# A software-pipelined macaron transformer block: own orders for the first and last steps, x loaded first, and shared banks for the attention output

### What is the reference?

```python
x = x + 0.5 * ffn(layernorm(x), w_gate, w_up, w_down)        # ffn1, weights int32 / 127
x = x + block(layernorm(x), ...)
x = x + 0.5 * ffn(layernorm(x), w_gate, w_up, w_down)        # ffn2

def ffn(x, g, u, d):   return (silu(x @ g.T) * (x @ u.T)) @ d.T         # hidden size 384

def block(x, ...):
    h = layernorm(x) * norm1_w + norm1_b
    Q, K, V = h @ wq.T, h @ wk.T, h @ wv.T                   # Q and K turned by rope
    attn_out = softmax(Q @ K.T / sqrt(8) + mask) @ V
    x = x + (attn_out @ wo.T) * ls1
    h2 = layernorm(x) * norm2_w + norm2_b
    return x + (gelu(h2 @ w1.T + b1) @ w2.T + b2) * ls2      # 512 hidden features
```

### What does the change do?

Every engine's walk becomes three lists: a first one that names pairs outright and covers what were the steps 0 to 4, the repeated list for ten steps (5 to 14), and a last one that counts pairs back from the end. All repeated lists are new too. The attention output gets a bank from the table like any other part, and there are now four such banks (`D0` to `D3`) in place of three and `bo`; the number of banks is the same. The first x is the first transfer, with the weight loads behind it. Clearing and weight preparation become entries of the lists, each with a semaphore of its own. A small exponential is computed on ScalarE before anything else.

```diff
+STEPS_GIVEN = 5
+PE_FIRST = (
+    (0, "lnT", "ffn1"), (0, "gate", "ffn1", 0), (0, "up", "ffn1", 0), (0, "gate", "ffn1", 1), (0, "up", "ffn1", 1),
+    (0, "gate", "ffn1", 2), (0, "up", "ffn1", 2), (0, "down", "ffn1"), (0, "lnT", "attn"), (1, "lnT", "ffn1"), (0, "qk", 0),
+    (1, "gate", "ffn1", 0), (1, "up", "ffn1", 0), (1, "gate", "ffn1", 1), (1, "up", "ffn1", 1), (1, "gate", "ffn1", 2),
+    (1, "up", "ffn1", 2), (0, "qk", 1), (1, "down", "ffn1"), (0, "v"), (0, "max", 0, 0), (0, "max", 0, 1),
...
 PE_ORDER = (
-    (2, "max", 0, 0), (5, "up", "ffn2", 2), (1, "down", "ffn1"), (2, "v"), (4, "lnT", "gelu"), (2, "max", 0, 1),
-    (3, "pv", 0), (2, "max", 1, 0), (5, "down", "ffn2"), (4, "w1", 0), (4, "w1", 1), (4, "w1", 2), (4, "w1", 3),
...
+    (2, "qk", 1), (3, "main", 1, 1), (1, "down", "ffn1"), (4, "lnT", "gelu"), (5, "down", "ffn2"), (2, "max", 0, 0),
+    (3, "pv", 0), (2, "max", 0, 1), (4, "w1", 0), (4, "w1", 1), (4, "w1", 2), (4, "w1", 3), (1, "lnT", "attn"),
...
+PE_LAST = (
...
+    (2, "w1", 2), (2, "w1", 3), (2, "w2"), (1, "pv", 0), (1, "pv", 1), (2, "lnT", "ffn2"), (1, "wo"),
+    (2, "gate", "ffn2", 0), (2, "up", "ffn2", 0), (2, "gate", "ffn2", 1), (2, "gate", "ffn2", 2), (2, "up", "ffn2", 1),
+    (2, "up", "ffn2", 2), (1, "lnT", "gelu"), (2, "down", "ffn2"), (1, "w1", 0), (1, "w1", 1), (1, "w1", 2), (1, "w1", 3),
+    (1, "w2"), (1, "lnT", "ffn2"), (1, "gate", "ffn2", 0), (1, "gate", "ffn2", 1), (1, "up", "ffn2", 0),
+    (1, "up", "ffn2", 1), (1, "gate", "ffn2", 2), (1, "up", "ffn2", 2), (1, "down", "ffn2"),
+)
+VE_FIRST = (
+    (0, "stat", "ffn1"), (0, "prep", "dequant"), (0, "prep", "ffn"), (0, "lo", "ffn1"), (0, "prep", "down"),
...
+SC_FIRST = (
+    (0, "prep", "table"), (0, "lnx", "ffn1"), (0, "lnh", "ffn1"), (0, "tanh", "ffn1", 0), (0, "tanh", "ffn1", 1),
...
+POOL_FIRST = (
+    (0, "prep", "nparts", 1), (0, "rs", "ffn1"), (0, "rs", "attn"), (1, "rs", "ffn1"), (0, "prep", "vblk", 0),
...
 BANK = {
...
+    ("qk", 1): "D0", ("main", 1, 1): "X", ("down", "ffn1"): "D3", ("lnT", "gelu"): "D2", ("down", "ffn2"): "D0",
+    ("max", 0, 0): "X", ("pv", 0): "D1", ("max", 0, 1): "X", ("w1", 0): "D3", ("w1", 1): "D0", ("w1", 2): "D2",
...
+def program(first, order, last):
+
+    yield from first
+    for k in range(STEPS_GIVEN, PAIRS - 1):
+        for lag, *part in order:
+            if 0 <= k - lag < PAIRS:
+                yield k - lag, *part
+    for back, *part in last:
+        yield PAIRS - back, *part
+
+
+def bank_users():
+
+    user, before = {}, {}
+    for pair, *part in program(PE_FIRST, PE_ORDER, PE_LAST):
+        part = tuple(part)
+        before[pair, part] = user.get(BANK[part])
+        user[BANK[part]] = part, pair
+    return before
...
+            sp.dma_start(x_in[0][:], x_view[0]).then_inc(x_loaded.sem, 16)
             for tile, name in FFN_LOADS:
                 sp.dma_start(tile, a[name]).then_inc(ffn_loaded.sem, 16)
...
-            pool.memset(mhalf[:], -0.5)
-            for n in range(2):
-                pool.memset(vblk[n][:], 0.0).then_inc(blocks_set.sem, 1)
-                pool.memset(nparts[n][:], 0.0).then_inc(blocks_set.sem, 1)
-            pool.wait_ge(blocks_set.sem, 4)
...
+                if name == "prep" and w == "nparts":
+                    pool.memset(nparts[c][:], 0.0).then_inc(nparts_set[c].sem, 1)
+                elif name == "prep" and w == "vblk":
+                    pool.memset(vblk[c][:], 0.0).then_inc(vblk_set[c].sem, 1)
...
+                if name == "prep":
+                    sc.wait_ge(mhalf_set.sem, 1)
+                    sc.activation(warm[:], mhalf[:], ACT.Exp)
...
                 elif name == "norm":
+                    bo = bd[BANK["pv", w]]
+                    ve.wait_ge(ot_done.sem, ot_done.of(i, w))
                     ve.wait_ge(pv_done.sem, pv_done.of(i, w + 1))
```

More of the change, by code:

```diff
@@ L72 @@
 ADDS = tuple(len(unit) for unit in SUMS)
-PE_ORDER = (
-    (2, "max", 0, 0), (5, "up", "ffn2", 2), (1, "down", "ffn1"), (2, "v"), (4, "lnT", "gelu"), (2, "max", 0, 1),
-    (3, "pv", 0), (2, "max", 1, 0), (5, "down", "ffn2"), (4, "w1", 0), (4, "w1", 1), (4, "w1", 2), (4, "w1", 3),
-    (1, "lnT", "attn"), (2, "max", 1, 1), (4, "w2"), (2, "nmT", 0), (1, "qk", 0), (0, "lnT", "ffn1"), (2, "main", 0, 0),
[4 rows of a table removed]
+STEPS_GIVEN = 5
+PE_FIRST = (
[4 rows of a table added]
+    (1, "lnT", "attn"), (0, "max", 1, 0), (2, "lnT", "ffn1"), (0, "nmT", 0), (0, "max", 1, 1), (2, "gate", "ffn1", 0),
+    (2, "gate", "ffn1", 1), (1, "qk", 0), (0, "main", 0, 0), (0, "nmT", 1), (2, "up", "ffn1", 0), (2, "gate", "ffn1", 2),
+    (0, "main", 0, 1), (2, "up", "ffn1", 1), (2, "up", "ffn1", 2), (0, "main", 1, 0), (1, "qk", 1), (2, "down", "ffn1"),
+    (0, "main", 1, 1), (1, "v"), (1, "max", 0, 0), (0, "pv", 0), (1, "max", 0, 1), (2, "lnT", "attn"), (1, "max", 1, 0),
+    (1, "nmT", 0), (3, "lnT", "ffn1"), (2, "qk", 0), (1, "max", 1, 1), (3, "gate", "ffn1", 0), (3, "gate", "ffn1", 1),
+    (3, "up", "ffn1", 0), (1, "main", 0, 0), (0, "pv", 1), (1, "main", 0, 1), (3, "up", "ffn1", 1), (0, "wo"),
+    (1, "nmT", 1), (3, "gate", "ffn1", 2), (1, "main", 1, 0), (2, "qk", 1), (2, "v"), (3, "up", "ffn1", 2),
+    (1, "main", 1, 1), (3, "down", "ffn1"), (0, "lnT", "gelu"), (1, "pv", 0), (2, "max", 0, 0), (0, "w1", 0), (0, "w1", 1),
+    (0, "w1", 2), (2, "max", 0, 1), (0, "w1", 3), (3, "lnT", "attn"), (2, "max", 1, 0), (0, "w2"), (4, "lnT", "ffn1"),
[4 rows of a table added]
+)
@@ new lines @@
+PE_ORDER = (
+    (2, "qk", 1), (3, "main", 1, 1), (1, "down", "ffn1"), (4, "lnT", "gelu"), (5, "down", "ffn2"), (2, "max", 0, 0),
+    (3, "pv", 0), (2, "max", 0, 1), (4, "w1", 0), (4, "w1", 1), (4, "w1", 2), (4, "w1", 3), (1, "lnT", "attn"),
+    (2, "max", 1, 0), (4, "w2"), (2, "nmT", 0), (0, "lnT", "ffn1"), (2, "main", 0, 0), (1, "qk", 0), (0, "gate", "ffn1", 0),
[4 rows of a table added]
+)
+PE_LAST = (
+    (3, "qk", 1), (4, "main", 1, 1), (5, "lnT", "gelu"), (2, "down", "ffn1"), (6, "down", "ffn2"), (5, "w1", 0),
+    (3, "max", 0, 0), (4, "pv", 0), (3, "max", 0, 1), (5, "w1", 1), (5, "w1", 2), (5, "w1", 3), (3, "max", 1, 0),
+    (2, "lnT", "attn"), (5, "w2"), (1, "lnT", "ffn1"), (3, "nmT", 0), (3, "max", 1, 1), (1, "gate", "ffn1", 0),
[4 rows of a table added]
+    (1, "down", "ffn1"), (4, "lnT", "gelu"), (5, "down", "ffn2"), (2, "max", 0, 0), (3, "pv", 0), (2, "max", 0, 1),
[4 rows of a table added]
+    (4, "down", "ffn2"), (3, "lnT", "gelu"), (1, "max", 0, 0), (2, "pv", 0), (1, "max", 0, 1), (3, "w1", 0), (3, "w1", 1),
+    (3, "w1", 2), (3, "w1", 3), (1, "max", 1, 0), (3, "w2"), (1, "nmT", 0), (1, "max", 1, 1), (2, "pv", 1),
+    (1, "main", 0, 0), (3, "lnT", "ffn2"), (2, "wo"), (1, "nmT", 1), (1, "main", 0, 1), (3, "gate", "ffn2", 0),
+    (3, "up", "ffn2", 0), (3, "gate", "ffn2", 1), (3, "up", "ffn2", 1), (1, "main", 1, 0), (3, "up", "ffn2", 2),
+    (2, "lnT", "gelu"), (3, "gate", "ffn2", 2), (1, "main", 1, 1), (3, "down", "ffn2"), (2, "w1", 0), (2, "w1", 1),
[5 rows of a table added]
+)
@@ new lines @@
+VE_FIRST = (
+    (0, "stat", "ffn1"), (0, "prep", "dequant"), (0, "prep", "ffn"), (0, "lo", "ffn1"), (0, "prep", "down"),
+    (0, "sg", "ffn1", 0), (0, "mul", "ffn1", 0), (0, "sg", "ffn1", 1), (0, "mul", "ffn1", 1), (0, "sg", "ffn1", 2),
+    (0, "mul", "ffn1", 2), (1, "stat", "ffn1"), (0, "res", "ffn1"), (0, "stat", "attn"), (0, "prep", "qk"),
[5 rows of a table added]
+    (3, "stat", "ffn1"), (2, "stat", "attn"), (1, "mx", 0, 0), (0, "prep", "w1"), (1, "mx", 0, 1), (0, "norm", 0),
+    (1, "mx", 1, 0), (3, "lo", "ffn1"), (1, "mx", 1, 1), (3, "sg", "ffn1", 0), (2, "rot", 0), (3, "sg", "ffn1", 1),
+    (3, "mul", "ffn1", 0), (0, "norm", 1), (3, "mul", "ffn1", 1), (0, "u2"), (0, "stat", "gelu"), (3, "sg", "ffn1", 2),
+    (3, "mul", "ffn1", 2), (4, "stat", "ffn1"), (2, "rot", 1), (3, "res", "ffn1"), (3, "stat", "attn"), (2, "mx", 0, 0),
+    (2, "mx", 0, 1), (1, "norm", 0), (2, "mx", 1, 0), (0, "x2"), (4, "lo", "ffn1"), (2, "mx", 1, 1), (4, "sg", "ffn1", 0),
+    (0, "stat", "ffn2"), (4, "sg", "ffn1", 1), (4, "mul", "ffn1", 0), (3, "rot", 0), (1, "norm", 1),
@@ L83 @@
 )
 VE_ORDER = (
[6 rows of a table removed]
+    (1, "mul", "ffn1", 1), (5, "lo", "ffn2"), (4, "u2"), (4, "stat", "gelu"), (5, "sg", "ffn2", 0), (1, "sg", "ffn1", 2),
+    (5, "mul", "ffn2", 0), (1, "mul", "ffn1", 2), (5, "sg", "ffn2", 1), (5, "mul", "ffn2", 1), (5, "sg", "ffn2", 2),
+    (2, "rot", 1), (5, "mul", "ffn2", 2), (0, "stat", "ffn1"), (1, "res", "ffn1"), (1, "stat", "attn"), (2, "mx", 0, 0),
+    (5, "res", "ffn2"), (2, "mx", 0, 1), (3, "norm", 0), (2, "mx", 1, 0), (4, "x2"), (0, "lo", "ffn1"), (4, "stat", "ffn2"),
@@ new lines @@
+    (1, "rot", 0), (0, "sg", "ffn1", 0), (0, "mul", "ffn1", 0), (2, "mx", 1, 1), (0, "sg", "ffn1", 1), (3, "norm", 1),
+)
+VE_LAST = (
+    (2, "mul", "ffn1", 1), (6, "lo", "ffn2"), (5, "u2"), (5, "stat", "gelu"), (2, "sg", "ffn1", 2), (6, "sg", "ffn2", 0),
```

(216 more changed lines are left out.)

7 lines of the change are left out of this document (3 added, 4 removed), and 69 rows, old and new, of tables (BANK, PE_FIRST, PE_LAST, PE_ORDER).

### Where does the old version spend its time?

The page is one execution under the profiler, slowest core; times in us unless marked ns, Lnnn a source line. Parts: engine busy times, 40 slices in busy tenths (PEclk is TensorE's granted clock), DMA queues, the critical chain, the costliest instruction groups (busy, mean ns, idle before and its releaser), DMA issues.

```text
span 791.7 us, 26721 instructions
## 1 busy us (share of the span) xinstructions
PE 715.8 (90%) x10848; PEld 582.8 (74%) x10848; DVE 546.2 (69%) x1282; ACT 547.1 (69%) x974; POOL 571.9 (72%) x841
## 2 busy tenths in 40 slices
PE   2488799999999999999999999999999999898775
PEld 1366677888888878788878788788878888676553
DVE  5375766876877777777868777778868676665432
ACT  2246748878878687778788686878688785857332
POOL 4137889987878796978878796968778787968310
PEclk9888989999999999999999999999999999999897
DMA  4000101001010101010010101010010101010000
GB/s 145 14 17 13 27 5 25 6 18 27 15 29 10 34 3 35 10 31 13 16 29 16 29 2 39 7 32 12 15 29 2 29 1 29 3 27 4 14 14 13
DMA packets 55609, 16.66 MB, mean 21 GB/s; under 512 B 37696, under 2 KB 54976, under 8 KB 55488
## 3 DMA queue, kind: packets, MB, share of 16 engines
q1 hardware_dynamic: 55488, 14.95, 8.1%
HBM read 6.54 MB, written 4.19 MB: 14 GB/s over the span
## 4 chain that ended last, share of the span: by engine, by line
PE 78%; ACT 9%; DVE 7%; issue 3%; POOL 2%; DMA 0%; ACTq 0%; DVEq 0%; SPq 0%; POOLq 0%
PE D L576 11%; PE D L507 9%; PE bx L632 8%; PE bx L604 8%; PE D L669 8%; PE bo L644 6%; PE D L509 6%; PE D L508 6%; PE D L562 4%; PE bx L543 3%; ACT L496 2%; PE bx L627 2%; ACT pT L479 2%; PE D L658 2%; ACT act L496 2%
## 5 line engine op out<-in xcount | busy, mean ns | idle before, releaser
L781 DVE TENSOR_REDUCE nm<-bx 128x8 f32<-128x512 f32 (+4 forms) x160 | 146.2, 964 | 66.4 <-PE bx L549 59.6
L391 POOL TENSOR_TENSOR psum<-psum,pT 128x368 f32<-128x368 f32 (+1 forms) x192 | 162.4, 846 | 7.5
L479 ACT ACTIVATE pT<-bx 128x1872 f32<-128x1872 f32 x64 | 111.9, 1748 | 22.3 <-PE bx L549 13.3
L733 DVE SCALAR_TENSOR_TENSOR th<-th,D 128x512 f32<-128x512 f32 x96 | 64.6, 685 | 48.1 <-ACT th L462 47.8
L576 PE MATMUL D<-wdown,act 128*128 128x128 f32 x768 | 92.9, 277 | 4.4 <-DVE act L740 4.3
L576 PEld LDWEIGHTS D<-wdown,act 128*128 128x128 f32 x768 | 89.1, 192 | 9.6 <-DVE th L733 3.4
L393 POOL TENSOR_TENSOR psum<-pT 128x128 f32<-128x128 f32 (+2 forms) x160 | 88.1, 568 | 0.0
L462 ACT ACTIVATE th<-D 128x512 f32<-128x512 f32 x96 | 55.5, 592 | 40.1 <-PE D L509 35.3
L604 PE MATMUL bx<-kT,qblk 32*128 32x156 f32 (+3 forms) x2048 | 77.8, 289 | 4.8 <-DVE nm L781 4.8
L740 DVE TENSOR_TENSOR act<-th,D 128x512 f32<-128x512 f32 x96 | 64.5, 683 | 21.4 <-PE D L509 21.2
L604 PEld LDWEIGHTS bx<-kT,qblk 32*128 32x128 f32 x2048 | 69.0, 187 | 11.0 <-DVE nm L781 5.6
(11 more groups left out here) (134 smaller groups left out, 1700.8 us busy)
## 6 DMA issues: line engine op xcount, KB each, us to landing
x_in<-in_x SPq DMA_DIRECT2D x16, 256.0 KB, 2.8
vblk<-vn SPq DMA_DIRECT2D x256, 16.0 KB, 1.8
out_y<-x SPq DMA_DIRECT2D x16, 256.0 KB, 2.3
w<-in_w SPq DMA_DIRECT2D x2, 256.0 KB, 5.2
bconst<-in_bconst SPq DMA_DIRECT2D x1, 414.0 KB, 4.6
fconst<-in_fconst SPq DMA_DIRECT2D x1, 276.0 KB, 4.1
gate_i<-in_w_gate SPq DMA_DIRECT2D x1, 192.0 KB, 2.5
up_i<-in_w_up SPq DMA_DIRECT2D x1, 192.0 KB, 2.5
```

What stands on the lines that cost most here:

```text
L391: pool.tensor_tensor(to, to, p[0], ALU.add).then_inc(acc_done.sem, 1)
L479: sc.activation(pT[w][:, :, at:at + wide], bxv[:, :, 0:wide], ACT.Exp, scale=HD ** -0.5).then_inc(exp_done.sem, 1)
L733: ve.scalar_tensor_tensor(t, t, 1.0, bd[BANK["gate", w, c]][:], ALU.add, ALU.mult).then_inc(sg_done[w].sem, 1)
L781: ins = ve.tensor_reduce(nm[w][:, run[0]:run[-1] + 1].rearrange("p b g -> p g b"), bxv[:, :, at:at + wide * len(run)].rearrange("p g (b c) ...
```

### How long did it take before?

| | before |
|---|---|
| time, median of 3 | 793.9 us (792.66 to 793.97) |
| the profiled execution's own time | 793.78 us |
| span of its records | 791.7 us |
| TensorE matmuls busy | 715.8 us (90%) |
| VectorE / ScalarE / GpSimd busy | 546.2 / 547.1 / 571.9 us |
| mean granted TensorE clock | 0.972 |
| DMA, mean over the span | 21 GB/s |

### What did the forecast say?

TensorE was taken to bound the kernel. Start, overlap and end were subtracted, with the middle unchanged: 793.9 - 4 - 10 - 6 = about 773 us, between 760 and 787 us.

### What happened to the run time?

The kernel now needs 1.0% less time.

The kernel after takes 785.54 us (median; 784.93 to 785.95) against 793.58 us of the kernel before beside it: a ratio of 0.990, with a 95% interval from 0.988 to 0.992. It is faster by 8.0 us; 20.6 us were forecast, and the time lies near the upper end of the range.

A forecast was written before the change was run, and what follows sets the result against it.

The forecast's parts named there:

- 14 us from the head: At the start of the kernel: about 4 us from earlier loads and preparation plus about 10 us from overlapping the first pairs.
- The middle was taken as unchanged: Steady middle steps: no gain or loss entered the sum, as TensorE is already busy 97.98 of 100 us there.
- The strongest way to the other side: Ten steady steps: TensorE waits 2.3 us more each at shared bank releases, costing 23 us, about 796 us; slower had chance 0.09.
- About 4 us from the earlier start: Kernel start: x first about 1.5 us, warmed table 1.28 us, clearing and weight work placed later 1 to 2 us.
- About 10 us from overlap up to 120 us, partly by the clock: From 20 to 120 us: starting pairs 1 and 2 early recovers about 10 us idle, partly through a higher granted clock.
- About 6 us from the end: Kernel end: interleaving pairs 14 and 15 before the last 32 us gives about 6 us; the last pair's chain stays serial.
- At most 2% in the middle: Middle: with TensorE busy 97.98 of 100 us, new step order and shared banks can give at most 2%.

### Why was the prediction right in direction and too large?

The kernel became 8.0 us faster where 20.6 were forecast. The cause: the listed ends win about 15 us, and the new repeated lists lose 7 to 8 of them in the middle. The same start and repeated lists without first and last lists took 800.6 us; with both, as in the kernel after, 785.5 us. The new repeated lists and banks in place of the old ones, with the same start and no lists for the ends, cost 7.8 us (800.6 against 792.9). Forecast were 14 us from the head, 6 from the end and nothing from the middle; by the work that TensorE had done, the head gave 10.7, the end 4.9, and the middle took 6.8.

*The middle was taken as unchanged.* This is the step that failed: a term of the sum was put at nothing, without a reason. The repeated lists were new as well, and their step takes 44.77 us against 44.04. TensorE now waits at the score banks, because the part that stands between two uses of them is over before VectorE has read them. In the kernel after, the second part of the row maxima comes behind the weighted sum (`pv`) alone (timeline):

```profile
338.75 1.89 PE L805 MATMUL D<-pT,vblk 128*32 128x156 f32 x64
338.96 2.47 DVE L948 TENSOR_REDUCE nm<-bx 128x8 f32<-128x512 f32 x4 [2.16 <-PE bx L764]
...
340.45 0.62 PE L810 MATMUL D<-psum,fconst 128*32 128x256 f32 x8
...
341.49 1.08 PE L764 MATMUL bx<-kT,qblk 32*128 32x156 f32 x24 [0.41 <-DVE nm L948]
```

The two products of `pv` end at 341.07 us, the reduction at 341.43; TensorE stands for 0.41 us. A second such place costs 0.47 us a step, where the second part of the scores of the pair's first sequence comes behind `pv` alone:

```profile
313.69 0.26 PE L707 MATMUL bx<-bconst 32*128 32x192 bf16 x4
...
314.64 2.10 DVE L948 TENSOR_REDUCE nm<-bx 128x12 f32<-128x1872 f32 x1
...
316.80 0.38 PE L701 MATMUL bx<-bconst 32*128 32x476 bf16 x4 [0.47 <-DVE nm L948]
```

The kernel before has `pv` alone between two uses of these banks too, and TensorE does not wait there:

```profile
345.24 0.26 PE L549 MATMUL bx<-bconst 32*128 32x192 bf16 x4
...
345.54 2.11 DVE L781 TENSOR_REDUCE nm<-bx 128x12 f32<-128x1872 f32 x1
...
347.71 0.39 PE L543 MATMUL bx<-bconst 32*128 32x508 bf16 x4
```

So `pv` alone is enough here when the reduction is the short one (2.11 us) and starts at once, 0.04 us after the last product into the banks. In the first place above it is the longer one, 2.47 us, and in the second it starts 0.69 us late, as VectorE still works at another entry of its list. A third wait, 0.73 us a step against 0.53 before, is at the fourth `w1` chunk, whose bank GELU of the first chunk has to read.

With a `w1` chunk moved ahead of the first place and an `up` chunk ahead of the second, the step fell to 43.46 us and the kernel to 774.0 us, with the same shared banks. So the loss went with the order of TensorE's list, and the sharing did not force it. What the sharing is worth by itself was not tried.

*The strongest way to the other side* was named as worse packing of the steady steps, 2.3 us a step at banks now shared by the attention output. Its direction was right, its size was 0.73 us, and its place was another: of the 10.1 us by which TensorE's waits grew over eight steps, 8.9 were at the score banks and none at a bank that the attention output had held. It belonged in the likeliest case, as a term of the sum, since every part of the middle had been put in a new order.

*About 4 us from the earlier start.* The first matmul came 4.5 us earlier, and so did the first `gate` product (11.16 against 15.67 us). But with the old lists this start was worth only 1.2 us of the kernel's time, since VectorE stood 4.90 us at the second pair's x before it finished the first pair's. An earlier start counts only if every engine's next entry can use it.

*About 10 us from overlap up to 120 us, partly by the clock.* Start and overlap together were forecast at 14 us; the lead by work done was 10.7 us at 200 us. It did not come between 20 and 60 us, where it was looked for first. There TensorE was idle for 15.8 us against 14.3, and its wait for the second layernorm of pair 0 stood as it had been; before and after:

```profile
34.70 1.09 PE L562 MATMUL D<-ident,xn 128*128 128x128 f32 x4 [5.91 <-ACT xn L427]
```

```profile
27.50 1.08 PE L720 MATMUL D<-ident,xn 128*128 128x128 f32 x4 [5.82 <-ACT xn L586]
```

The lead was 4.5 us at 20 us, 2.9 at 60 and 10.3 at 120, so what overlap gave, about 6 us, came behind 60 us. Over the first 120 us the granted clock gave nothing: its mean was 0.90 against 0.89. From 20 to 40 us it was 0.66 (0.84 before) and from 60 to 120 us 0.95 (0.89). In both kernels the matmuls behind that wait start 0.43 us apart again, where those ahead of it had come to 0.23.

*About 6 us from the end.* The trace shows 4.9 us against the kernel before; against the same repeated lists run out to the end, the last lists won 10.1 us.

*At most 2% in the middle.* This bound holds: with two parts of TensorE's list moved the step is 1.3% shorter than before. The Trainium skill, Perfetto Trace Analysis, section Identifying the Most-Contended Engine, holds that matmul busy time is a poor measure of headroom and points, beside the share of peak arithmetic, to the share of weight loads. The traces agree on the first and only in part on the second. From 200 to 560 us TensorE is busy 354.8 us before and 355.6 us with the parts moved, almost the same, while the weight loads grow from 291.3 to 298.4 us as the step gets shorter; but the kernel after, whose step is 1.7% longer than before, has 290.8 us of weight loads, hardly fewer.

### What carries over to other kernels?

When a software pipeline gets a new order for its ends and for its repeated part, price the two apart: time the old repeated order with the new start, and count each engine's waits per step in the middle. A repeated list with 10 steps multiplies a wait of 0.4 us, so look first at each pair of parts that use the same PSUM bank, and compare what stands between them with the time that the reader of the bank needs and with when its own list lets it start. The Trainium skill, Perfetto Trace Analysis, section Matmuls, advises rotating matmul groups through different banks so that the reading of one runs beside the next group; here one part of the scores fills all four score banks, so that they cannot rotate, and one more product between their uses at two places did the same work: 1.3 us a step, with the wait at `w1` gone as well.

### What was not expected of the hardware?

In the first stretch the granted clock is given as 1.00, yet the matmuls of 512 columns in the kernel after start 0.43 us apart up to 14.29 us and 0.23 us apart from 14.71 us (timeline; start and duration come first):

```profile
13.43 0.63 PE L667 MATMUL D<-hT_ffn,wup 128*128 128x512 f32 x1
13.86 0.63 PE L665 MATMUL D<-hT_ffn,wgate 128*128 128x512 f32 x1
14.29 0.58 PE L666 MATMUL D<-hT_ffn,wgate 128*128 128x512 f32 x1
14.71 0.40 PE L667 MATMUL D<-hT_ffn,wgate 128*128 128x512 f32 x1
14.95 0.40 PE L665 MATMUL D<-hT_ffn,wup 128*128 128x512 f32 x1
```

By these starts 512 columns ran at the lower of the two levels, 1.2 GHz, and then near the higher, 2.4 GHz; TensorE had been idle up to 8.49 us and from 9.58 to 11.16 us. In this stretch the pace of the matmuls tells more about the level than the granted clock does. Also, the same products show less busy time in the new order: 354.8 us in 360 at 44.04 us a step is 43.4 us a step, 344.2 us in 360 at 44.77 us is 42.8. So 0.6 us of the 1.3 us of added idle time a step did not show in the period. Why is not known; the ends of matmuls are modelled in the profile, so busy time is not exact.
